# A two-layer transformer kernel: softmax sums over GpSimd's pair sums in the first attention layer, and four groups of value products in a row in the second

## The chip, the cores and the metric

One core of a Trainium2 chip runs the whole program. The metric is the time of one execution on the device in microseconds (us). Three runs of the kernel before are given, and one further execution that the hardware profiler recorded.

## What is computed

The reference has two layers over x of 16 batches, 256 tokens and width 128 (float32). Each layer normalises x, runs an attention of 16 heads of width 8, and multiplies its result by a gate before it is added to x. The first layer's attention has a bias table over the relative position; the second is causal and mixes in an identity and a uniform matrix. The gates come from a mixture of experts (first layer) and from a low-rank linear layer (second).

```python
def _L0_attn_ref(...):
    ...
    scores = jnp.einsum('bhtd,bhsd->bhts', q, k) / np.sqrt(D_HEAD)
    scores = scores + _rpe_bias(T, w1_rpe, b1_rpe, w2_rpe, b2_rpe)[None]
    attn = jax.nn.softmax(scores, axis=-1)
    out = jnp.einsum('bhts,bhsd->bhtd', attn, v)
    ...
x = x + s * g
...
def _L1_attn_ref(...):
    ...
    attn = jax.nn.softmax(scores, axis=-1)
    ...
    new_attn = resid_gain * attn + skip_gain * eye[None, None] - centre_gain * uniform[None, None]
    out = jnp.einsum('bhqk,bhkd->bhqd', new_attn, v)
    ...
```

The change touches the two attentions alone, and there the product of the softmax's numerators with the values and with ones (the row sums by which the result is divided).

## The kernel before

The function `attention` builds both attention layers. It is written as a software pipeline by hand: the function `pipeline` (line 585) runs one body per step and engine, for steps −1 to 17, the first of them written out, then rounds of three steps in a hardware loop, then the rest written out. In step k the kernel makes the first pass over batch k (all scores with queries on partitions, for the row maxima), the second pass over batch k − 1 (the scores once more with keys on partitions, and their exponentials), the values of batches k − 1 and k − 2, and the queries and keys of batch k + 1. LOOP (line 1025) is the first step inside the loop, 3 in both layers, with 4 rounds. From step 3 on the first layer gives two small jobs to GpSimd that VectorE does before (the residues of queries and keys, `rest_one` and `rest_two`, and the parts of the maxima, `parts_gpsimd`).

A pass is cut in units. The first layer has 8 units a batch, each four heads by 256 queries by one half (128) of the keys; units 2i and 2i + 1 are the two key halves of the same four heads. The second layer has 6 units, since half of the square is masked: four of 256 columns a head and two of 128. The class `Units` writes the order down: A0 A1 A2 B0 A3 B1 ... A7 B5 B6 B7 for the first layer, where A is a unit of the first pass and B one of the second; the units share three slots of PSUM in turn (`slot_free` waits until the slot's last reader is done).

In the first layer a B unit goes from TensorE (line 1413) to VectorE (`add_bias`, line 1188, adds the bias table and writes probs) to ScalarE (line 1323, the exponential, in place) and back to TensorE (`values`, line 1428). `values` multiplies unit j with the values (vpad) into the first half of the PSUM tile od, and for the first layer with ones (onespad) into its second half: two groups of four matmuls in float32, which the chip runs as eight, one head in each 32-column strip. Units 0 and 1 are multiplied behind B3, 2 and 3 behind B5, 4 and 5 behind B7, 6 and 7 in the next step behind A0 (`last_values`, line 1463). When the last is done, `divide` (line 1192) takes the reciprocal of the sums (line 1198) and multiplies (line 1203). At a step's end TensorE transposes the parts of the row maxima (line 1512) once GpSimd has made them (lines 1137 to 1143, after the last maximum, line 1178); ScalarE copies them, and a DMA lays them as rows beside the queries, where the next step's second pass reads them.

In the second layer the sums are made otherwise already: GpSimd adds the two key parts of the same heads (`add_tiles`, line 1128, four adds a batch), and TensorE multiplies the four results with ones (`sums`, line 1447, in the next step at position 4). Values 0 and 1 are multiplied behind B3, 2 and 3 behind B5, then comes the transpose of the maxima (line 1512), then in the next step, ahead of its first unit, values 4 and 5. GpSimd's adds wait for values 4 and 5, and its residues stand behind the adds in its queue; their results go through DRAM (parts_d) and are loaded as the stacks qs and ks, for which the next step's first unit waits.

```python
                for what in range(2 if layer == 0 else 1):
                    for n, h in enumerate(heads):
                        i, q = h // 4, h % 4
                        lhs = vpad[:, b, 4 * c + q, 32 * i:32 * i + 32] if what == 0 else onespad[:, i, :]
...
                    if kind == "B" and j >= 3 and j % 2 and s.has(-1):
                        values(s, -1, j - 3)
                        values(s, -1, j - 2)
```

Of the kernel before, what the change touches and what calls it, by code (L numbers as in the profile page):

```python
# [21 lines left out]
ALU = mybir.AluOpType  # L22
# [8 lines left out]
B, T, D = 16, 256, 128  # L31
# [948 lines left out]
def attention(nc, v, layer):  # L980
# [3 lines left out]
    NU = U.count  # L984
# [7 lines left out]
    od = ps[:, 6, :]  # L992
    misc = ps[:, 7, :]

    def sem(name):
        return v.sem(f"l{layer}_{name}")
# [4 lines left out]
    pv_done = sem("pv_done")  # L1001
    if layer:
        added = sem("added")
        sum_done = sem("sum_done")
    qk_full, v_full = sem("qk_full"), sem("v_full")
# [13 lines left out]
    else:  # L1019
        e_full, e_evac, shaped = sem("e_full"), sem("e_evac"), sem("shaped")  # L1020
        fin_done = sem("fin")
        out_st = [sem(f"out_st{i}") for i in range(3)]
    STACK_DMAS = 2
    PROJECT = 10 if layer else 11
    GROUPS = 4
    LOOP = 3

# [25 lines left out]
    def emit(eng, body):  # L1053
        pipeline(eng, body, -1, LOOP, 4, B + 1, 3, B)

    with nc.Block() as block:
# [65 lines left out]
        def add_tiles(pool, s, g):  # L1122
# [5 lines left out]
            nc.gpsimd.tensor_tensor(later, later, second, ALU.add).then_inc(added, 1)  # L1128

        def parts_gpsimd(pool, s):  # L1130

            m = mx[:, s.buf()].rearrange("p t h -> p h t")
            nothing = onespad[:].rearrange("p a b -> p (a b)")[:, 8:8 + 2 * H].rearrange("p (h t) -> p h t", t=2)
            n = 4 * s.n()
            pool.wait_ge(used["A"], NU * (s.n() + 1))
            pool.wait_ge(mt_full, s.n(-1) + 1)
            nc.gpsimd.tensor_tensor(m3[:, 0], m, nothing, ALU.add).then_inc(max_parts, 1)
            pool.wait_ge(max_parts, n + 1)
            nc.gpsimd.tensor_tensor(mres[:], m, m3[:, 0], ALU.subtract).then_inc(max_parts, 1)
            pool.wait_ge(max_parts, n + 2)  # L1140
            nc.gpsimd.tensor_tensor(m3[:, 1], mres[:], nothing, ALU.add).then_inc(max_parts, 1)
            pool.wait_ge(max_parts, n + 3)
            nc.gpsimd.tensor_tensor(m3[:, 2], mres[:], m3[:, 1], ALU.subtract).then_inc(max_parts, 1)

        @block.gpsimd
        def _(pool):
# [14 lines left out]
            def body(s):  # L1161
                if layer and s.has(-2):
                    for g in range(GROUPS):
                        add_tiles(pool, s, g)
                if s.has(1) and (layer or s.k >= LOOP):
                    rest_one(pool, nc.gpsimd, s)
                    rest_two(pool, nc.gpsimd, s)
                if layer == 0 and s.has() and s.k >= LOOP:
                    parts_gpsimd(pool, s)

            emit(pool, body)

        @block.vector
        def _(dve):
# [7 lines left out]
            def add_bias(s, j, slot):  # L1182
# [3 lines left out]
                if s.has(-2):  # L1186
                    dve.wait_ge(pv_done, NU * s.n(-2) + j + 1)
                nc.vector.tensor_tensor(probs[:, j, :].rearrange("p (h n) -> p h n", n=T),  # L1188
# [3 lines left out]
            def divide(s):  # L1192

                if layer == 0:
                    dve.wait_ge(pv_done, NU * (s.n(-2) + 1))
                else:
                    dve.wait_ge(sum_done, GROUPS * (s.n(-2) + 1))
                nc.vector.reciprocal(rden[:], od[:, T:2 * T]).then_inc(rd_done, 1)  # L1198
# [54 lines left out]
            def body(s):  # L1253
# [3 lines left out]
                for pos, (kind, j) in enumerate(U.order):  # L1257
                    if layer == 0 and pos == 1 and s.has(-2):
                        divide(s)
                    if U.exists(s.k, kind):  # L1260
                        (maximum if kind == "A" else add_bias if layer == 0 else lambda *a: None)(s, j, U.slot(s.k, pos))
                    if kind == "A" and j == NU - 1 and s.has() and (layer or s.k < LOOP):
                        maximum_parts(s)
# [4 lines left out]
                    if layer == 0 and s.has(1):  # L1268
                        if pos == 1 and s.k < LOOP and s.k != 0:
                            rest_one(dve, nc.vector, s)  # L1270
                        if pos == 4 and s.k < LOOP and s.k != 0:
                            rest_two(dve, nc.vector, s)
# [88 lines left out]
        def _(pe):  # L1361
# [66 lines left out]
            def values(s, d, j):  # L1428
# [8 lines left out]
                t0 = 0 if w == T else P  # L1437
                for what in range(2 if layer == 0 else 1):
                    for n, h in enumerate(heads):
# [6 lines left out]

            def sums(s, g):

                pe.wait_ge(added, GROUPS * s.n(-2) + g + 1)
                for q in range(4):  # L1450
                    mm = nc.tensor.matmul(od[32 * q:32 * q + 32, T:2 * T], onespad[:, g, :], probs[:, g, T * q:T * q + T],  # L1451
                                          start=False, stop=(g == GROUPS - 1), skip_group_check=True)
                mm.then_inc(sum_done, 1)
# [8 lines left out]
            def body(s):  # L1462
                def last_values():
                    if s.has(-2):
                        values(s, -2, NU - 2)
                        values(s, -2, NU - 1)

# [4 lines left out]
                for pos, (kind, j) in enumerate(U.order):  # L1472
# [28 lines left out]
                    if U.exists(s.k, kind):  # L1501
                        (first_pass if kind == "A" else second_pass)(s, pos, j)
                    if kind == "B" and j >= 3 and j % 2 and s.has(-1):
                        values(s, -1, j - 3)
                        values(s, -1, j - 2)
                    if layer and pos == 4 and s.has(-2):
                        for g in range(GROUPS):
                            sums(s, g)
                if s.has():
# [59 lines left out]
```

## Time and profile before

| | us |
|---|---|
| median of three runs | 1062.07 |
| lowest and highest | 1054.4, 1064.04 |
| the profiled execution | 1061.93 |
| its span, first to last instruction | 1060.1 |
| TensorE's mean granted clock, share of full | 0.934 |
| busy: TensorE, VectorE, ScalarE, GpSimd | 870.7, 732.3, 458.8, 393.1 |
| the first layer's steps (about) | 107 to 492 of the span |
| the second layer's steps (about) | 758 to 1058 |

In the views PE is TensorE, PEld its weight loads, DVE VectorE, ACT ScalarE, POOL GpSimd, and SPq, ACTq the queues that issue DMAs. A timeline row has the start, the time, the engine, the line of the kernel, the operation, what it writes and reads with partitions by elements, how many instructions the row merges, and in brackets how long the engine stood idle before it and what ended that. Matmuls are pipelined, so a PE row's time overlaps the next row's; starts are what to compare. The granted clock is a share of full speed, 1.00 being 2.4 GHz and 0.50 being 1.2 GHz.

### The profile page before, as it was taken

The numbers are of one execution on the slowest core, as the hardware profiler recorded it, in microseconds if no ns is written. First come the engines' busy times: TensorE is split into PE (matmuls) and PEld (weight loads), VectorE is DVE, ScalarE is ACT, GpSimd is POOL, SyncE is SP. The second block draws the span as 40 slices with busy tenths as digits, with TensorE's granted clock in tenths as the row PEclk, the third lists the DMA queues.
The fourth block names the chain that finished last, engine by engine and source line by source line (L and its number), as shares of the span: only waits on it lengthen the run. The fifth ranks groups of instructions, "written<-read, shape, count | busy, mean of one in ns | idle before, by whom it ended". The sixth has DMA issues, their size and how long they took to land. (4 is left out here: it accounts for less than half of the span.)

```text
span 1060.1 us, 22714 instructions
## 1 busy us (share of the span) xinstructions
PE 870.7 (82%) x7813; PEld 548.8 (52%) x7814; DVE 732.3 (69%) x1177; ACT 458.8 (43%) x808; POOL 393.1 (37%) x421
## 2 busy tenths in 40 slices
PE   0884876999999999987999999225399999999986
PEld 0742443555555555543555555124266667676763
DVE  6564776998999998985655555275366677777763
ACT  1251343545445545443333333158155455555542
POOL 7007772111111111100677767472133435353432
PEclk9996897999999999997999999756799999999998
DMA  4697441432233332212111211230535353534420
GB/s 133 210 157 170 106 114 35 89 74 61 61 75 73 82 71 60 62 67 76 49 55 53 57 55 52 76 103 1 119 92 103 82 113 88 111 93 103 95 43 11
DMA packets 105528, 88.21 MB, mean 83 GB/s; under 512 B 12566, under 2 KB 97498, under 8 KB 102410
## 3 DMA queue, kind: packets, MB, share of 16 engines
q1 hardware_dynamic: 96780, 76.54, 31.6%
q0 software_dynamic: 4352, 8.99, 2.8%
q10 hardware_dynamic: 4352, 2.10, 0.9%
q8 instruction: 28, 0.46, 0.2%
q14 instruction: 16, 0.12, 0.0%
HBM read 45.69 MB, written 41.11 MB: 82 GB/s over the span
## 5 line engine op out<-in xcount | busy, mean ns | idle before, releaser
L1178 DVE TENSOR_REDUCE mx<-ps 128x4 f32<-128x1024 f32 (+1 forms) x224 | 269.7, 1218 | 108.8 <-PE ps L1393 75.7
L1323 ACT ACTIVATE probs<-probs 128x1024 f32<-128x1024 f32 x128 | 135.3, 1057 | 168.3 <-DVE probs L1188 165.8
L1188 DVE TENSOR_TENSOR probs<-ps,tabB 128x1024 f32<-128x1024 f32 x128 | 152.5, 1214 | 3.8 <-PE ps L1413 3.8
L1328 ACT ACTIVATE probs<-ps 128x1024 f32<-128x1024 f32 x96 | 96.5, 1024 | 96.2 <-PE ps L1451 38.7
L1442 PE MATMUL ps<-probs,vpad 128*32 128x256 f32 (+1 forms) x2048 | 134.7, 364 | 2.6 <-ACT probs L1323 1.1
L1128 POOL TENSOR_TENSOR probs<-probs 128x512 f32<-128x512 f32 x64 | 78.9, 1264 | 139.9 <-PE ps L1442 139.9
L1385 PE MATMUL ps<-tabA,eyeb 128*128 128x512 bf16 x256 | 100.5, 393 | 29.9 <-DVE probs L1188 18.0
L1387 PE MATMUL ps<-ks,qs 96*128 96x256 bf16 x512 | 100.3, 277 | 0.0
L1413 PE MATMUL ps<-qs,ks 99*128 99x256 bf16 x512 | 76.2, 278 | 16.8 <-DVE mx L1178 11.4
L1115 POOL TENSOR_TENSOR qkr<-qkf,qk 128x512 f32<-128x512 f32 x28 | 32.4, 1155 | 142.9 <-ACT qk L1295 142.9
L669 PE MATMUL ps<-qs,probs 128*128 x144 | 81.6, 649 | 1.4
L1198 DVE RECIPROCAL rden<-ps 128x256 f32<-128x256 f32 x32 | 56.2, 1756 | 38.3 <-PE ps L1451 26.7
L730 DVE TENSOR_SCALAR probs<-ps 128x256 f32<-128x256 f32 x72 | 30.6, 425 | 74.1 <-PE ps L671 74.0
L1442 PE MATMUL ps<-probs,onespad 128*32 128x256 f32 x1024 | 81.5, 391 | 0.0
L763 POOL TENSOR_TENSOR probs<-probs 128x256 f32<-128x256 f32 x72 | 53.4, 742 | 70.9 <-ACT probs L717 61.6
L766 POOL DMA_INDIRECT mixed<-probs x72 | 72.5, 1007 | 12.0 <-issue 11.7
L1442 PEld LDWEIGHTS ps<-probs,vpad 128*32 128x32 f32 x2048 | 51.9, 110 | 45.7 <-issue 17.9
L1387 PEld LDWEIGHTS ps<-ks,qs 96*128 96x128 bf16 x512 | 51.4, 100 | 36.8 <-issue 3.5
L1156 POOL DMA_INDIRECT slots_in<-rows,place x64 | 62.4, 975 | 19.7 <-issue 18.9
L1413 PEld LDWEIGHTS ps<-qs,ks 99*128 99x128 bf16 x512 | 45.3, 98 | 42.1 <-DVE mx L1178 27.3
L711 ACT ACTIVATE probs<-ps 128x256 f32<-128x256 f32 x72 | 27.7, 384 | 87.8 <-PE ps L681 87.8
L1120 POOL TENSOR_TENSOR qk<-qkr,qk 128x512 bf16<-128x512 f32 x28 | 32.3, 1154 | 68.6 <-ACT qk L1299 68.6
(227 smaller groups left out, 1606.1 us busy)
## 6 DMA issues: line engine op xcount, KB each, us to landing
parts_d<-qk SPq DMA_DIRECT2D x64, 192.0 KB, 2.3
qs<-parts_d SPq DMA_DIRECT2D x32, 384.0 KB, 4.8
ks<-parts_d SPq DMA_DIRECT2D x32, 384.0 KB, 6.6
parts_d<-qk SPq DMA_DIRECT2D x64, 128.0 KB, 1.9
slots_in<-probs SPq DMA_DIRECT2D x1, 4680.0 KB
probs<-slots_in SPq DMA_DIRECT2D x72, 65.0 KB, 1.8
parts_d<-qk SPq DMA_DIRECT2D x64, 64.0 KB, 1.6
probs<-mixed SPq DMA_DIRECT2D x16, 256.0 KB, 3.2
```

The costliest lines, as they stand in the source:

```text
L669: nc.tensor.matmul(ps[:, b, :], xgT[:, b, :], wgu[:, bass.ds(e, 1), :].rearrange("p a n -> p (a n)"), start=True, stop=False)
L766: nc.gpsimd.indirect_dma_start(v.mixed[:, :], bass.IndirectOffsetOnAxis(ap=rows[:, b:b + 1], axis=0), yo[:, b % 4, :], None).then_inc(y_st ...
L1128: nc.gpsimd.tensor_tensor(later, later, second, ALU.add).then_inc(added, 1)
L1156: nc.gpsimd.indirect_dma_start(v.slots_in[:, :], bass.IndirectOffsetOnAxis(ap=v.place[:, k, t:t + 1], axis=0), v.rows[:, t, :], None).then ...
L1178: nc.vector.tensor_reduce(mx[:, s.buf(), t, heads[0]:heads[-1] + 1], ring[:, slot].rearrange("p (h n) -> p h n", n=w), AX.X, ALU.max).then ...
L1188: nc.vector.tensor_tensor(probs[:, j, :].rearrange("p (h n) -> p h n", n=T), ring[:, slot].rearrange("p (h n) -> p h n", n=T), v.tabB[:, h ...
L1323: nc.scalar.activation(probs[:, j, :], probs[:, j, :], ACT.Exp).then_inc(exp_done, 1)
L1328: nc.scalar.activation(probs[:, j, :], ring[:, slot], ACT.Exp).then_inc(exp_done, 1)
L1385: nc.tensor.matmul(o[:, T * n:T * n + 2 * T], eyeb[:], v.tabA[:, h:h + 2, off:off + T], start=True, stop=False, skip_group_check=True)
L1387: mm = nc.tensor.matmul(at, q, ks[0:MROW, b, h, :], start=False, stop=True, skip_group_check=True)
L1413: mm = nc.tensor.matmul(at, k, qs[0:MROW + PARTS, b, h, :], start=(n % 2 == 0), stop=True, skip_group_check=True)
L1442: mm = nc.tensor.matmul(od[32 * q:32 * q + 32, T * what + t0:T * what + T], lhs, probs[:, j, w * n:w * n + w], start=(j == 0 and what == 0 ...
```

## The change

In the first layer, from batch 2 on (EARLY = 2), units 0 to 5 are no longer multiplied with ones. GpSimd adds units 2g and 2g + 1 after their values are multiplied (`add_chunks`, g from 0 to 2, 1024 columns each), and TensorE multiplies the sum with ones (`sums`): g = 0 behind values 2 and 3, g = 1 behind values 4 and 5, g = 2 behind values 6 and 7 in the next step. Units 6 and 7 keep their own sums. `divide` and `add_bias` wait for the new sums. LOOP becomes 6, so that six steps from 0 on are written out ahead of the loop, which has three rounds; OWN keeps GpSimd's other jobs from step 3 on. In the second layer LATE = 2 moves values 2 and 3 from behind B5 to the next step's start, ahead of values 4 and 5.

```diff
+    added, sum_done = sem("added"), sem("sum_done")
...
+    LATE = 2 if layer else 6
     PROJECT = 10 if layer else 11
-    GROUPS = 4
-    LOOP = 3
+    GROUPS = 4 if layer else 3
+    LOOP = 3 if layer else 6
+    OWN = 3
+    EARLY = 0 if layer else 2
+
+    def early(s, d):
+
+        return s.k + d < EARLY
...
-        pipeline(eng, body, -1, LOOP, 4, B + 1, 3, B)
+        pipeline(eng, body, -1, LOOP, (B - 1 - LOOP) // 3, B + 1, 3, B)
...
+        def add_chunks(pool, s, g):
+
+            if early(s, -1):
+                return
+            pool.wait_ge(pv_done, NU * s.n(-1) + 2 * g + 2)
+            nc.gpsimd.tensor_tensor(probs[:, 2 * g, :], probs[:, 2 * g, :], probs[:, 2 * g + 1, :], ALU.add).then_inc(added, 1)
...
-                if s.has(1) and (layer or s.k >= LOOP):
+                if s.has(1) and (layer or s.k >= OWN):
                     rest_one(pool, nc.gpsimd, s)
                     rest_two(pool, nc.gpsimd, s)
-                if layer == 0 and s.has() and s.k >= LOOP:
+                if layer == 0 and s.has(-1):
+                    add_chunks(pool, s, 0)
+                if layer == 0 and s.has() and s.k >= OWN:
                     parts_gpsimd(pool, s)
+                if layer == 0 and s.has(-1):
+                    add_chunks(pool, s, 1)
+                    add_chunks(pool, s, 2)
...
                 if s.has(-2):
-                    dve.wait_ge(pv_done, NU * s.n(-2) + j + 1)
+                    if j >= 2 * GROUPS or early(s, -2):
+                        dve.wait_ge(pv_done, NU * s.n(-2) + j + 1)
+                    elif j % 2:
+                        dve.wait_ge(added, GROUPS * s.n(-2 - EARLY) + j // 2 + 1)
+                    else:
+                        dve.wait_ge(sum_done, GROUPS * s.n(-2 - EARLY) + j // 2 + 1)
...
                     dve.wait_ge(pv_done, NU * (s.n(-2) + 1))
-                else:
-                    dve.wait_ge(sum_done, GROUPS * (s.n(-2) + 1))
+                if not early(s, -2):
+                    dve.wait_ge(sum_done, GROUPS * (s.n(-2 - EARLY) + 1))
...
-                for what in range(2 if layer == 0 else 1):
+                for what in range(2 if layer == 0 and (j >= 2 * GROUPS or early(s, d)) else 1):
...
-            def sums(s, g):
-
-                pe.wait_ge(added, GROUPS * s.n(-2) + g + 1)
+            def sums(s, d, g):
+
+                if early(s, d):
+                    return
+                pe.wait_ge(added, GROUPS * s.n(d - EARLY) + g + 1)
+                at = g if layer else 2 * g
                 for q in range(4):
-                    mm = nc.tensor.matmul(od[32 * q:32 * q + 32, T:2 * T], onespad[:, g, :], probs[:, g, T * q:T * q + T],
+                    mm = nc.tensor.matmul(od[32 * q:32 * q + 32, T:2 * T], onespad[:, g, :], probs[:, at, T * q:T * q + T],
                                           start=False, stop=(g == GROUPS - 1), skip_group_check=True)
...
-                        values(s, -2, NU - 2)
-                        values(s, -2, NU - 1)
+                        for j in range(LATE, NU):
+                            values(s, -2, j)
+                        if layer == 0:
+                            sums(s, -2, GROUPS - 1)
...
-                    if kind == "B" and j >= 3 and j % 2 and s.has(-1):
+                    if kind == "B" and j >= 3 and j % 2 and j - 2 < LATE and s.has(-1):
                         values(s, -1, j - 3)
                         values(s, -1, j - 2)
+                        if layer == 0 and j >= 5:
+                            sums(s, -1, (j - 5) // 2)
```

The order of instructions on GpSimd in one step of the first layer, before, in the loop (lines 1115 and 1120 are `rest_one` and `rest_two`, 1137 to 1143 the parts of the maxima):

```order
L1115 TENSOR_TENSOR qkr<-qkf,qk 128x512
L1120 TENSOR_TENSOR qk<-qkr,qk 128x2x256
L1135 REGISTER_ALU
L1137 TENSOR_TENSOR m<-mx,onespad 128x32
L1138 ISA
L1139 TENSOR_TENSOR mres<-mx,m 128x32
L1140 REGISTER_ALU
L1141 TENSOR_TENSOR m<-mres,onespad 128x32
L1142 REGISTER_ALU
L1143 TENSOR_TENSOR m<-mres,m 128x32
```

and after, in a step written out, where nothing stands between them (1140 is the new add, 1149 to 1155 are the parts):

```order
L1120 TENSOR_TENSOR qkr<-qkf,qk 128x512
L1125 TENSOR_TENSOR qk<-qkr,qk 128x2x256
L1140 TENSOR_TENSOR probs<-probs 128x1024
L1149 TENSOR_TENSOR m<-mx,onespad 128x32
L1151 TENSOR_TENSOR mres<-mx,m 128x32
L1153 TENSOR_TENSOR m<-mres,onespad 128x32
L1155 TENSOR_TENSOR m<-mres,m 128x32
L1140 TENSOR_TENSOR probs<-probs 128x1024 x2
```

One add of 1024 columns stands ahead of the parts, two behind them.

On TensorE, the first layer's end of a step and start of the next, inside the loop, before (from unit B7, line 1413, over the values and sums of units 4 and 5, line 1442, to the transpose, line 1512):

```order
L1413 MATMUL ps<-qs,ks 128x256 x4
L1442 MATMUL ps<-probs,vpad 32x256 x4
L1442 MATMUL ps<-probs,onespad 32x256 x4
L1436 REGISTER_ALU
L1442 MATMUL ps<-probs,vpad 32x256 x4
L1442 MATMUL ps<-probs,onespad 32x256 x4
L1511 REGISTER_ALU
L1512 MATMUL ps<-eyeb,m 96x128
L1385 MATMUL ps<-tabA,eyeb 128x512
```

and after, where line 1435 is the unit, 1464 the values, 1476 the new sums and 1541 the transpose:

```order
L1435 MATMUL ps<-qs,ks 128x256 x4
L1464 MATMUL ps<-probs,vpad 32x256 x4
L1458 REGISTER_ALU
L1464 MATMUL ps<-probs,vpad 32x256 x4
L1473 REGISTER_ALU
L1476 MATMUL ps<-probs,onespad 32x256 x4
L1540 REGISTER_ALU
L1541 MATMUL ps<-eyeb,m 96x128
L1407 MATMUL ps<-tabA,eyeb 128x512
```

Both groups of ones are gone, and one over the added pair of units 2 and 3 stands between the values and the transpose.

On TensorE, the second layer's end of a step, inside the loop, before (from the last scores, line 1424, to the next step's first unit, line 1391):

```order
L1424 MATMUL ps<-qs,ks 128x128 x4
L1442 MATMUL ps<-probs,vpad 32x256 x4
L1436 REGISTER_ALU
L1442 MATMUL ps<-probs,vpad 32x256 x4
L1511 REGISTER_ALU
L1512 MATMUL ps<-eyeb,m 96x128
L1436 REGISTER_ALU
L1442 MATMUL ps<-probs,vpad 32x128 x8
L1436 REGISTER_ALU
L1442 MATMUL ps<-probs,vpad 32x128 x8
L1391 MATMUL ps<-maskA,eyeb 128x2x128
```

and after:

```order
L1446 MATMUL ps<-qs,ks 128x128 x4
L1540 REGISTER_ALU
L1541 MATMUL ps<-eyeb,m 96x128
L1464 MATMUL ps<-probs,vpad 32x256 x4
L1458 REGISTER_ALU
L1464 MATMUL ps<-probs,vpad 32x256 x4
L1458 REGISTER_ALU
L1464 MATMUL ps<-probs,vpad 32x128 x8
L1458 REGISTER_ALU
L1464 MATMUL ps<-probs,vpad 32x128 x8
L1413 MATMUL ps<-maskA,eyeb 128x2x128
```

The transpose moved ahead of the values of units 2 and 3; nothing else moved.

## Rows read from the trace of the kernel before

**Rows 1.** Busy time by stretch: length, PE, PEld, DVE, ACT, POOL, clock, DMA.

```profile
175.59:448.49 272.90, 256.81 (x2653) 149.34 (x2654) 249.56 (x229) 134.91 (x192) 39.75 (x72) 1.00 0.32 71
334.85:357.56 22.71, 21.39 (x222) 12.46 (x223) 20.80 (x20) 11.24 (x16) 3.32 (x6) 1.00 0.31 70
476.00:480.20 4.20, 4.20 (x36) 2.30 (x29) 1.77 (x2) 2.71 (x3) 0.00 (x0) 0.50 1.05 354
```

**Rows 2.** Timeline of DVE, end of step 10, and step 15's reciprocal.

```profile
347.40 1.23 DVE L1178 TENSOR_REDUCE mx<-ps 128x4 f32<-128x1024 f32 x1 [0.15 <-PE ps L1387]
...
350.00 1.22 DVE L1178 TENSOR_REDUCE mx<-ps 128x4 f32<-128x1024 f32 x1
351.13 3.48 DVE L1188 TENSOR_TENSOR probs<-ps,tabB 128x1024 f32<-128x1024 f32 x3
355.66 1.23 DVE L1178 TENSOR_REDUCE mx<-ps 128x4 f32<-128x1024 f32 x1 [1.05 <-PE ps L1387]
357.56 1.76 DVE L1198 RECIPROCAL rden<-ps 128x256 f32<-128x256 f32 x1 [0.67 <-PE ps L1442]
...
448.49 1.76 DVE L1198 RECIPROCAL rden<-ps 128x256 f32<-128x256 f32 x1 [0.67 <-PE ps L1442]
```

**Rows 3.** Timeline of PE at the same step's end.

```profile
352.33 0.64 PE L1442 MATMUL ps<-probs,vpad 128*32 128x256 f32 x8
...
353.49 0.64 PE L1442 MATMUL ps<-probs,vpad 128*32 128x256 f32 x8
353.95 0.61 PE L1442 MATMUL ps<-probs,onespad 128*32 128x256 f32 x8
354.49 0.26 PE L1512 MATMUL ps<-eyeb,m 128*96 128x128 bf16 x1
354.59 0.38 PE L1385 MATMUL ps<-tabA,eyeb 128*128 128x512 bf16 x1
...
356.44 0.61 PE L1442 MATMUL ps<-probs,vpad 128*32 128x256 f32 x8
356.87 0.61 PE L1442 MATMUL ps<-probs,onespad 128*32 128x256 f32 x8
```

**Rows 4.** Timeline of ACT and POOL at the same step's end.

```profile
351.30 0.26 POOL L1137 TENSOR_TENSOR m<-mx,onespad 128x32 bf16<-128x32 f32 x1 [8.00 <-DVE mx L1178]
...
352.29 0.24 POOL L1143 TENSOR_TENSOR m<-mres,m 128x32 bf16<-128x32 f32 x1
...
352.38 3.32 ACT L1323 ACTIVATE probs<-probs 128x1024 f32<-128x1024 f32 x3 [1.54 <-DVE probs L1188]
```

**Rows 5.** POOL's adds elsewhere: a group by line (mean ns), a line's minimum/median/maximum.

```profile
L763 POOL TENSOR_TENSOR probs<-probs 128x256 f32<-128x256 f32 x72 | 53.4, 742 | 70.9 <-ACT probs L717 61.6 <-DVE probs L739 8.1
...
L824 POOL TENSOR_TENSOR probs<-probs x8: 1254/1262/1707, 686.5 to 716.4; 128x512 f32<-128x512 f32 x8
```

**Rows 6.** Timeline between the layers: POOL's adds, one that ACT waits for.

```profile
686.48 1.25 POOL L824 TENSOR_TENSOR probs<-probs 128x512 f32<-128x512 f32 x1 [11.43 <-DMA probs<-mixed]
687.76 0.63 ACT L884 ACTIVATE probs<-probs 128x512 f32<-128x512 f32 x1 [17.67 <-POOL probs L824]
...
693.22 1.71 POOL L828 TENSOR_TENSOR probs<-probs 128x512 f32<-128x512 f32 x1
```

**Rows 7.** Timeline of DVE and POOL in the first layer, step 14.

```profile
432.44 1.21 DVE L1188 TENSOR_TENSOR probs<-ps,tabB 128x1024 f32<-128x1024 f32 x1
...
433.07 1.16 POOL L1120 TENSOR_TENSOR qk<-qkr,qk 128x512 bf16<-128x512 f32 x1 [3.53 <-ACT qk L1299]
```

**Rows 8.** Timeline of PE in step 16, the first layer's last second pass.

```profile
472.51 1.65 PE L1413 MATMUL ps<-qs,ks 99*128 99x256 bf16 x12 [2.04 <-DMA qs<-mT]
```

**Rows 9.** Timeline of DVE and PE, second layer, end of a step.

```profile
889.42 0.19 DVE L1233 TENSOR_TENSOR m<-mres,m 128x32 bf16<-128x32 f32 x1
...
890.41 1.07 PE L1442 MATMUL ps<-probs,vpad 128*32 128x256 f32 x16
...
891.41 0.26 PE L1512 MATMUL ps<-eyeb,m 128*96 128x128 bf16 x1
891.60 1.08 PE L1442 MATMUL ps<-probs,vpad 128*32 128x128 f32 x32
```

**Rows 10.** Waits in the second layer: us in total, times, longest us.

```profile
PE ps L1391 <- DMA ks<-parts_d: 19.3, 12, 11.6
```

More of the change, by code:

```diff
@@ L1001, in attention @@
     pv_done = sem("pv_done")
-    if layer:
-        added = sem("added")
-        sum_done = sem("sum_done")
+    added, sum_done = sem("added"), sem("sum_done")
     qk_full, v_full = sem("qk_full"), sem("v_full")
@@ L1261, in body @@
                         (maximum if kind == "A" else add_bias if layer == 0 else lambda *a: None)(s, j, U.slot(s.k, pos))
-                    if kind == "A" and j == NU - 1 and s.has() and (layer or s.k < LOOP):
+                    if kind == "A" and j == NU - 1 and s.has() and (layer or s.k < OWN):
                         maximum_parts(s)
@@ L1268, in body @@
                     if layer == 0 and s.has(1):
-                        if pos == 1 and s.k < LOOP and s.k != 0:
+                        if pos == 1 and s.k < OWN and s.k != 0:
                             rest_one(dve, nc.vector, s)
-                        if pos == 4 and s.k < LOOP and s.k != 0:
+                        if pos == 4 and s.k < OWN and s.k != 0:
                             rest_two(dve, nc.vector, s)
@@ L1502, in body @@
                         (first_pass if kind == "A" else second_pass)(s, pos, j)
-                    if kind == "B" and j >= 3 and j % 2 and s.has(-1):
+                    if kind == "B" and j >= 3 and j % 2 and j - 2 < LATE and s.has(-1):
                         values(s, -1, j - 3)
                         values(s, -1, j - 2)
+                        if layer == 0 and j >= 5:
+                            sums(s, -1, (j - 5) // 2)
                     if layer and pos == 4 and s.has(-2):
                         for g in range(GROUPS):
-                            sums(s, g)
+                            sums(s, -2, g)
                 if s.has():
```

## The prediction

> **What bounds the kernel now.** I read the table of busy time by stretch first. In the first layer's even part, from the reciprocal of step 3 (175.59) to that of step 15 (448.49), twelve steps take 272.90 us, 22.74 each; DVE is busy for 249.56 of them and TensorE, at a granted clock of 1.00, for 256.81 [rows 1]. Two engines that full leave little: DVE lacks 23.3 us, 1.9 a step. So the second view is DVE's timeline over one step, where the reader is to see the three places at which DVE waits: 0.15 us before one maximum, 1.05 us before the first maximum of the next batch, 0.67 us before the reciprocal [rows 2]. Elsewhere its instructions follow one another every 1.13 us. DVE's own work sets the step, and the end of the step, where PE is late, adds the rest.
>
> The third view is PE's timeline at that end [rows 3]. I call the value products of units 4 to 7 v4 to v7, each with its own sums (onespad) o4 to o7, the transpose of the maxima M, the first scores of the next batch A0. The order is v4 o4 v5 o5 M A0 v6 o6 v7 o7, and the next group starts 0.43 to 0.46 us after the one before. v5 starts at 353.49, when ScalarE is done with the first of three exponentials from 352.38 on, that of unit 5 (a third of 3.32 us later, 353.49) [rows 4]. The reciprocal starts 0.69 us after o7 [rows 2, 3].
>
> **The change part by part.**
>
> *PE's saving in the first layer.* From batch 2 on, six groups of sums per batch go (0.43 us each) and three come: 1.3 us less for PE in a step. It counts only where DVE waits for PE. The pair v0, v1 early in the step gets 0.87 us shorter; that covers the 0.15 us that DVE waits behind it [rows 2]: −0.15 us a step.
>
> *Where the new sums stand.* Call them s0, s1, s2. s0 follows v2, v3 and its input was added long before (GpSimd idles 8.00 us ahead of the parts of the maxima [rows 4]). s1 follows v5, where o5 stood: M and A0 are behind it in PE's queue. s2 follows o7, and the reciprocal waits for it. v6 and v7 keep their sums.
>
> *The wait for s1.* GpSimd's queue holds add 0, then the four parts of the maxima, then add 1 and add 2. The parts wait for the last maximum, which ends at 351.22 (350.00 plus 1.22); they run from 351.30, the last from 352.29 for 0.24, to 352.53 [rows 2, 4]. Add 1 could have run earlier by its data but stands behind them. It starts at some 352.58.
>
> Its length is not in the trace at 1024 columns. Adds of two float32 inputs take 742 ns (mean) for 256 columns and 1262 (median) for 512 [rows 5]: 2.03 ns a column, so 1262 plus 512 of them is 2.30 us; I take 2.28. Bounds: not under the 1.25 us of half its size [rows 6]; not over two of the longest such adds beside DVE, 2 times 1.71, 3.42 [rows 6]. It ends at 354.86. A waiting engine starts some 0.03 us after a GpSimd add (686.48 plus 1.25 against 687.76 [rows 6]): s1 at 354.89, where o5 started at 353.95. So M and A0 are 0.94 us later, and so is everything behind them.
>
> *s2.* Add 2 runs from 354.86 to 357.14. PE comes to s2 at 356.87 plus 0.94 plus 0.43, 358.24, so that add is hidden, and s2 itself is not: 0.43 us more ahead of the reciprocal, which starts 1.37 us later. Behind it DVE runs without a wait, as now; no other wait of the change is late there (add_bias waits for sums of the batch before, done a step earlier or at this step's start). The step: 22.74 plus 0.94 plus 0.43 less 0.15 is 23.96, 1.22 us longer. Twelve steps have this end, from that of step 3 to that of step 14: +14.6 us. Bounds by the add alone: at 1.25 us s1 stands where o5 stood and a step costs 0.28, +3.4; at 3.42 it is 2.08 plus 0.43 less 0.15, 2.36, +28.
>
> *A rule on GpSimd beside DVE.* Where both run on tiles of SBUF, the trace shows GpSimd's 512-column add at 1.71 instead of 1.25 us [rows 6]. In the first layer it shows none of that: GpSimd's 1.16 us from 433.07 lies half beside an add_bias that keeps its 1.21 [rows 7]. The Trainium skill ("SBUF — State Buffer", section "Who interferes with whom") says that a DVE instruction with two SBUF inputs blocks a GpSimd one that reads SBUF, while one with a single SBUF input does not. By that rule the add keeps 2.28 us, since DVE reads PSUM and at most one SBUF tile here; the collision stays as a rival.
>
> *The last steps of the layer.* The second pass of the last batch waits 2.04 us for the rows that M makes, at 472.51 [rows 8]; M is 0.94 less 0.15 later, +0.8. Behind it PE runs at a granted clock of 0.50 [rows 1], where each group costs twice 0.43, and v0, v1 lose two of these, −1.7, of which I count −1.4, since the slow stretch then lasts over the next scores. Together −0.6; bounds −1.5 to +1.
>
> *Six steps written out.* Step 15 stands outside the loop already, and DVE waits 0.67 us for its reciprocal at 448.49 as in the loop [rows 2]. The mean of the twelve steps, 22.74, is 0.03 above a step inside one turn, 22.71 [rows 1]: turns cost 0.4 us in all, and one of four goes. I take 0, bounds −0.4 and +1 (three more steps of code to bring in, which no row prices).
>
> *The second layer.* Before: scores, v2 v3, M, v4 v5, A0; after: scores, M, v2 to v5, A0. The products are the same. M stands at 891.41, 1.00 us after v2's start, though the two groups need 0.87: the change from these products to M costs 0.13, and the change to them as much at most; one such pair goes, some 0.2 us a step [rows 9]. M's inputs come in time (DVE's last part ends at 889.61, the scores give PE free at 890.41 [rows 9]), and v2 no longer covers a late one. But A0 waits for the load of ks in twelve places, 19.3 us in all, 11.6 of it the longest, before the even part [rows 10]. That load starts from GpSimd's adds, which start behind v4, and v4 moves only 0.2. Where the load sets the step, half or none of the 0.2 is left: 15 steps by −0.1, −1.5; bounds 0 and 15 by −0.2, −3; beyond them, +1 if M now and then stalls PE with v2 behind it, and rival 2.
>
> **Sum.** Against the profiled execution (1061.93 us, 1.83 of it around its span of 1060.1): +14.6 − 0.6 + 0 − 1.5 = +12.5, so 1074.4. The median of the runs shown is 1062.07, 0.14 higher; the difference is nothing here. One per cent, about what a measurement of this kernel can tell from no change, is 10.6 us: 1072.7.
>
> **The rivals.**
>
> 1. *The add is short, s1 is not late.* If it took 1.4 us or less (352.58 to 353.95), the first layer would cost 12 times 0.28 less 0.6, +2.8: 1063.2. For it: GpSimd is idle most of the layer. Against: the two sizes that the trace has.
>
> 2. *The second layer gives back what the first costs (not slower).* Place: A0 behind the load of ks. If the longer run of products hid that wait, the 7.7 us of it past the first would go with 15 times 0.2: −10.7 in place of −1.5, 1065.2. It decides from 0.2 us a step on, up to 0.7. Against: nothing in the load's own chain starts over 0.2 us earlier. Together with rival 1 it gives 1054.0; faster by over 1% (under 1051.4) would take more than both.
>
> 3. *The adds collide with DVE.* At 1.71 for 1.26 the add takes 3.1 us, 0.82 more, twelve times: 1084.2.
>
> 4. *The clock falls.* PE idles a further 0.9 us in each step, and behind the wait of 2.04 us at 472.51 it ran at half clock [rows 1, 8]. If M to s2 (354.49 to 357.73 by rows 3, 3.2 us) ran so in every step, 12 times 3.2 more, 1113. Against: the 1.3 us that PE idles in a step now (272.90 less 256.81, by twelve) come with a clock of 1.00 [rows 1].
>
> **How the numbers follow.** Forecast 0.66 (1069 to 1080 for itself: the add 2.0 to 2.6 us, the second layer 0 to −3); rival 1 0.10; rival 2 0.08 and both together 0.04; rival 3 0.08; rival 4 0.04. Low end 1063, which takes in rivals 1 and 2 alone; high end 1084, rival 3's edge; 0.04 is left out below and some 0.08 above. About 0.7 of the forecast and rivals 3 and 4 lie above 1072.7: slower 0.58. Faster by over 1%, for what I have not seen: 0.03. Within 1%: 0.39.
>
> **What would show it.** Right: add 1 at 2.2 to 2.4 us starting 0.05 us behind the parts; PE idle some 0.9 us ahead of s1 with GpSimd as its releaser; DVE's waits at the step's end 2.0 and 1.1 us in place of 1.05 and 0.67, the 0.15 gone; the step at 23.9 to 24.0; the second layer within 3 us of now. Wrong: s1 following v5 without a wait, DVE's add_bias over 1.21 us beside the adds, a granted clock under 0.99 in the even part, or second-layer steps over 0.3 us shorter.

## The result and the profile after

The changed kernel takes 1078.43 us (median of 10 runs, 1069.81 to 1082.83), the kernel before 1058.73 us (10 runs). The ratio, that of the means (1077.55 and 1059.03 us), is 1.0175, 95% interval 1.0142 to 1.0208: slower by 18.5 us. Here and below a ratio counts executions in the fast state alone, which leaves out two of the kernel with one pair added (1095 and 1699 us) and one of the kernel before (1071 us). Forecast were +12.5 us and 1074.4 us, in a range from 1063 to 1084.

The profiled execution took 1083.14 us, 21.2 more than that of before (1061.93). The starts of the reciprocals divide both spans; they are read from VectorE's timelines.

| stretch | before, us | after, us | difference |
|---|---|---|---|
| start to the reciprocal of step 3 | 175.59 | 179.63 | +4.0 |
| even part, twelve steps | 272.90 | 289.23 | +16.3 |
| last steps of the first layer | 40.37 | 39.87 | −0.5 |
| from there to the second layer's first reciprocal | 302.72 | 304.10 | +1.4 |
| second layer, first to last reciprocal | 260.15 | 259.63 | −0.5 |
| the rest, with what lies around the span | 10.20 | 10.68 | +0.5 |

Most of it, 16.3 us, lies in the even part. Busy time there by stretch (length, PE, PEld, DVE, ACT, POOL, granted clock, DMA), with two single steps and two pieces of the second of them:

```profile
179.63:468.86 289.23, 250.93 (x2365) 136.63 (x2366) 248.44 (x228) 136.50 (x192) 123.90 (x108) 0.99 0.31 67
...
371.39:395.35 23.96, 20.82 (x198) 11.39 (x199) 20.70 (x19) 11.46 (x16) 10.33 (x9) 1.00 0.31 67
395.35:421.02 25.67, 22.41 (x198) 11.81 (x199) 20.70 (x19) 11.35 (x16) 10.31 (x9) 0.93 0.28 62
412.00:416.00 4.00, 2.11 (x29) 0.57 (x27) 2.96 (x3) 3.12 (x3) 3.78 (x5) 1.00 0.00 0
416.00:422.00 6.00, 6.00 (x52) 3.02 (x53) 2.21 (x2) 0.62 (x3) 1.59 (x1) 0.72 0.02 4
```

Against [rows 1] DVE's work is the same (248.44 for 249.56 us) and TensorE's is 5.9 us less, yet the stretch is 16.3 us longer: both engines wait. Eleven steps take 23.88 to 24.10 us, mean 23.96; the one from 395.35 takes 25.67. DVE at the end of a step, after:

```profile
339.58 3.48 DVE L1210 TENSOR_TENSOR probs<-ps,tabB 128x1024 f32<-128x1024 f32 x3
345.18 1.23 DVE L1195 TENSOR_REDUCE mx<-ps 128x4 f32<-128x1024 f32 x1 [2.12 <-PE ps L1409]
347.51 1.76 DVE L1220 RECIPROCAL rden<-ps 128x256 f32<-128x256 f32 x1 [1.10 <-PE ps L1476]
```

The two waits are 2.12 and 1.10 us where [rows 2] has 1.05 and 0.67, and the wait of 0.15 us early in the step is gone. PE at the same end:

```profile
341.94 0.64 PE L1464 MATMUL ps<-probs,vpad 128*32 128x256 f32 x8 [1.03 <-ACT probs L1345]
343.45 0.64 PE L1476 MATMUL ps<-probs,onespad 128*32 128x256 f32 x8 [0.87 <-POOL probs L1140]
344.01 0.26 PE L1541 MATMUL ps<-eyeb,m 128*96 128x128 bf16 x1
344.11 0.38 PE L1407 MATMUL ps<-tabA,eyeb 128*128 128x512 bf16 x1
...
346.40 0.61 PE L1464 MATMUL ps<-probs,onespad 128*32 128x256 f32 x8
346.83 0.61 PE L1476 MATMUL ps<-probs,onespad 128*32 128x256 f32 x8
```

From v5 to the transpose it is 2.07 us (341.94 to 344.01), where [rows 3] has 1.00. Between them s1 (343.45) waits for GpSimd, whose add 1 and add 2 start 0.20 us behind the start of the last part of the maxima:

```profile
340.82 0.24 POOL L1155 TENSOR_TENSOR m<-mres,m 128x32 bf16<-128x32 f32 x1
341.02 4.70 POOL L1140 TENSOR_TENSOR probs<-probs 128x1024 f32<-128x1024 f32 x2
```

Add 1 alone ends at some 343.37, half of 4.70 behind 341.02. The groups of instructions by line, shapes kept apart, give the adds' mean and that of add_bias (last number before the second bar, ns):

```profile
L1210 DVE TENSOR_TENSOR probs<-ps,tabB 128x1024 f32<-128x1024 f32 x128 | 152.6, 1214 | 2.2 <-PE ps L1435 2.2
...
L1140 POOL TENSOR_TENSOR probs<-probs 128x1024 f32<-128x1024 f32 x42 | 98.8, 2366 | 50.2 <-PE ps L1464 50.2
```

An add takes 2366 ns, beside an add_bias that keeps its 1.21 us [rows 7]. In the second layer PE's waits show where the shorter products went (us in total, times, longest):

```profile
PE ps L1413 <- DMA ks<-parts_d: 23.0, 15, 11.7
```

It was 19.3 us in 12 places [rows 10]: PE comes to the load sooner and waits longer.

The 4.0 us ahead of the even part lie at a place that the prediction does not look at. There GpSimd stores rows into slots_in with 32 small transfers, waits until they have landed, and only then starts its second round (two copies and 32 more). After, from POOL's and SP's timelines:

```profile
119.42 0.32 SPq L1084 DMA_DIRECT2D qs<-parts_d  x1
...
119.83 0.97 POOL L1168 DMA_INDIRECT slots_in<-rows,place  x1 [0.30 <-issue]
126.71 0.24 POOL L1164 COPY rows<-rowid 128x32 f32<-128x32 f32 x1 [5.91 <-DMA slots_in<-rows,place]
```

And before:

```profile
119.86 0.97 POOL L1156 DMA_INDIRECT slots_in<-rows,place  x1 [0.30 <-issue]
122.73 0.24 POOL L1152 COPY rows<-rowid 128x32 f32<-128x32 f32 x1 [1.91 <-DMA slots_in<-rows,place]
...
120.71 0.32 SPq L1079 DMA_DIRECT2D qs<-parts_d  x1
```

The last of the 32 is issued at the same time in both (119.83, 119.86). SyncE's load of the stacks, 384 KB each for qs and ks, starts 0.41 us ahead of it after, 0.85 us behind it before, and GpSimd waits 4.0 us longer for the stores where the load is ahead.

### The profile page after: what moved, and what is told of

It reads as the page before. It is cut to its first block and busy times, and to the rows that moved or that the text cites. A ratio compares the mean times of both kernels' runs of the same rounds, so it can differ in the third digit from the quotient of the medians.

```text
span 1081.3 us, 22009 instructions
## 1 busy us (share of the span) xinstructions
PE 859.5 (79%) x7477; PEld 535.6 (50%) x7478; DVE 732.3 (68%) x1177; ACT 458.3 (42%) x808; POOL 490.7 (45%) x463
## 5 line engine op out<-in xcount | busy, mean ns | idle before, releaser
L1464 PE MATMUL ps<-probs,vpad 128*32 128x256 f32 (+1 forms) x2048 | 128.1, 367 | 15.4 <-ACT probs L1345 14.8
L1140 POOL TENSOR_TENSOR probs<-probs 128x1024 f32<-128x1024 f32 x42 | 98.8, 2366 | 50.2 <-PE ps L1464 50.2
L1435 PE MATMUL ps<-qs,ks 99*128 99x256 bf16 x512 | 79.1, 280 | 22.5 <-DVE mx L1195 16.1
L1120 POOL TENSOR_TENSOR qkr<-qkf,qk 128x512 f32<-128x512 f32 x28 | 32.3, 1155 | 110.9 <-ACT qk L1317 110.9
L1476 PE MATMUL ps<-probs,onespad 128*32 128x256 f32 x848 | 59.6, 394 | 13.2 <-POOL probs L1140 10.5
```

Of the source, the lines that this page charges most:

```text
L1140: nc.gpsimd.tensor_tensor(probs[:, 2 * g, :], probs[:, 2 * g, :], probs[:, 2 * g + 1, :], ALU.add).then_inc(added, 1)
L1435: mm = nc.tensor.matmul(at, k, qs[0:MROW + PARTS, b, h, :], start=(n % 2 == 0), stop=True, skip_group_check=True)
L1464: mm = nc.tensor.matmul(od[32 * q:32 * q + 32, T * what + t0:T * what + T], lhs, probs[:, j, w * n:w * n + w], start=(j == 0 and what == 0 ...
```

## The experiments

The theory: add 1 stands behind the parts of the maxima in GpSimd's queue, s1 therefore waits in PE's, and the transpose and A0 behind s1 are late. The rivals: the adds cost by running at all (beside DVE), the code written out costs, the second layer's order costs, the clock.

### The second layer's part alone

```diff
-                        values(s, -2, NU - 2)
-                        values(s, -2, NU - 1)
+                        for j in range(2 if layer else NU - 2, NU):
+                            values(s, -2, j)
...
-                    if kind == "B" and j >= 3 and j % 2 and s.has(-1):
+                    if kind == "B" and j >= 3 and j % 2 and (layer == 0 or j == 3) and s.has(-1):
```

> Only the second layer's part of the change, on the kernel before (values of units 2 to 5 in a row behind the transpose of the maxima). If my term for it holds: 0 to 3 us under the kernel before, ratio 0.997 to 1.000, the step's transpose some 1 us earlier and the first unit of the next step 0.1 to 0.2 us earlier. Rival (the second layer is where the extra 6 us over my forecast come from): ratio 1.003 to 1.008, with TensorE waiting at the transpose or longer for the load of ks.

Measured: ratio 1.0003 [0.9972, 1.0033]; from the first to the last reciprocal of the second layer 256.37 us. That stretch is no measure of 3 us: in the next run, which leaves the second layer as it was before, it is 256.37 as well, in the profile of before 260.15. The part is worth nothing that can be told from zero. In a step of its trace M starts 0.23 us behind the last scores (884.40 behind 884.17), where it was 1.31 us before (891.41 behind 890.10). A0 follows these scores by 2.70 us in both, as PE now waits for ks:

```profile
886.87 0.28 PE L1391 MATMUL ps<-maskA,eyeb 128*128 128x256 bf16 x1 [0.38 <-DMA ks<-parts_d]
```

### The code written out alone

```diff
-    LOOP = 3
+    LOOP = 3 if layer else 6
+    OWN = 3
```

with the uses of LOOP and the count of rounds as in the change, and no sums moved.

> Only the six steps written out in the first layer (LOOP = 6, OWN = 3), nothing else changed. My term: 0, between -0.4 and +1 us, ratio 1.000, steps of 22.7 us as before. Rival (more code to bring in slows the start of the first layer, which began its even part 4 us later in the changed kernel): ratio 1.003 to 1.005, with GpSimd's second pair of copies some 4 us later, at 126 to 127 us.

Measured: ratio 1.0009 [0.9979, 1.0038], even part 272.82 us against 272.90. Writing the steps out costs nothing that can be told from zero.

### Add 1 ahead of the parts in GpSimd's queue

```diff
                 if layer == 0 and s.has(-1):
                     add_chunks(pool, s, 0)
+                    add_chunks(pool, s, 1)
                 if layer == 0 and s.has() and s.k >= OWN:
                     parts_gpsimd(pool, s)
                 if layer == 0 and s.has(-1):
-                    add_chunks(pool, s, 1)
                     add_chunks(pool, s, 2)
```

> The changed kernel with GpSimd's add of units 2 and 3 ahead of the parts of the maxima in its queue. Theory (the parts ahead of that add hold the sums behind unit 5, and with them the transpose and the next first unit): the add runs from the end of unit 3's values, the parts behind it end about when unit 5's values do, the sums start without a wait, the step goes from 24.1 to some 23.1 us, and 11 of the changed kernel's 18 us go: ratio to the kernel before 1.005 to 1.009. Rival (the adds cost by running at all, through SBUF or the clock): ratio stays at 1.014 to 1.021.

Measured: ratio 1.0035 [1.0011, 1.006], below the range expected by the theory and far from the rival's. GpSimd in that run:

```profile
330.45 2.37 POOL L1140 TENSOR_TENSOR probs<-probs 128x1024 f32<-128x1024 f32 x1 [2.16 <-PE ps L1464]
...
333.76 0.24 POOL L1155 TENSOR_TENSOR m<-mres,m 128x32 bf16<-128x32 f32 x1
334.28 2.37 POOL L1140 TENSOR_TENSOR probs<-probs 128x1024 f32<-128x1024 f32 x1 [0.28 <-PE ps L1464]
```

and PE:

```profile
333.53 0.64 PE L1464 MATMUL ps<-probs,vpad 128*32 128x256 f32 x8 [1.04 <-ACT probs L1345]
333.99 0.61 PE L1476 MATMUL ps<-probs,onespad 128*32 128x256 f32 x8
334.53 0.26 PE L1541 MATMUL ps<-eyeb,m 128*96 128x128 bf16 x1
```

s1 follows v5 by 0.46 us without a wait, the transpose comes 1.00 us behind v5 as in [rows 3], and DVE's wait ahead of the next maximum is 1.05 again. A step takes 22.94 us (275.32 by twelve). The same adds, in the same number and as long, now cost 0.2 us a step instead of 1.2.

### s1 behind the next step's first scores

Here the adds keep their places, and s1 alone moves: behind A0, so that neither the transpose nor A0 stands behind its wait.

```diff
+                        if layer == 0:
+                            sums(s, -2, 1)
...
-                        if layer == 0 and j >= 5:
-                            sums(s, -1, (j - 5) // 2)
+                        if layer == 0 and j == 5:
+                            sums(s, -1, 0)
```

> The changed kernel with the sums over units 2 and 3 moved on TensorE from behind unit 5's values, ahead of the transpose, to behind the next step's first unit. Theory: nothing waits for the add any more; the transpose and the next first unit come 0.43 us earlier than in the kernel before, but six groups instead of four stand ahead of the reciprocal, so the step is 0.28 us longer than before (23.0), ratio 1.001 to 1.004. Rival (adds cost by running at all): ratio 1.014 to 1.021.

Measured: ratio 1.0037 [1.0012, 1.0063], as the theory expected; a step takes 22.97 us (275.61 by twelve). DVE at a step's end:

```profile
335.53 1.22 DVE L1195 TENSOR_REDUCE mx<-ps 128x4 f32<-128x1024 f32 x1 [0.62 <-PE ps L1409]
338.35 1.76 DVE L1220 RECIPROCAL rden<-ps 128x256 f32<-128x256 f32 x1 [1.60 <-PE ps L1476]
```

The maximum comes 0.43 us sooner than in [rows 2], the reciprocal pays for s1 and s2. Two edits that have only the removal of this wait in common, one on GpSimd, one on PE, give the same step.

### The changed kernel again

> The changed kernel once more, unedited. If the 4 us that its profile showed ahead of the even part (GpSimd waits 5.91 us instead of 1.91 us for its first 32 stores of slots_in) and the one step end of twelve at half clock belong to the change, they stand here again: that wait over 4 us, the first reciprocal of the even part at 178 to 181, one or two steps of 25 us or more, even part 288 to 291 us, ratio 1.0142 to 1.0208. If they are chance: a wait of 1.9 to 2.4 us, the first reciprocal near 175.6, steps all at 23.9 to 24.1 us, and a ratio of 1.012 to 1.015.

Measured: ratio 1.0179 [1.0145, 1.0214]. Neither expectation holds whole. The stores: GpSimd waits 1.92 us, and the even part begins at 174.25, so the 4 us of the first profile do not come in every execution of the changed kernel. The even part: 289.25 us, again eleven steps of 23.88 to 24.10 and one, this time the first, of 25.53, in which the clock falls (busy time by stretch):

```profile
174.25:463.50 289.25, 250.85 (x2365) 136.31 (x2366) 248.42 (x229) 136.55 (x192) 123.99 (x108) 0.99 0.31 67
194.00:200.50 6.50, 6.43 (x59) 3.08 (x60) 1.95 (x2) 1.43 (x3) 2.32 (x2) 0.74 0.03 6
```

A second such step lies behind the even part (step 16, 24.77 instead of 23.08 us), so the last steps of the layer take 41.64 us here.

### The wait made longer

```diff
+            if g == 1:
+                if s.k > EARLY + 1:
+                    pool.wait_ge(extra, s.n(-1 - EARLY))
+                nc.gpsimd.tensor_tensor(cum[:], v.onesT[:], v.onesT[:], ALU.add).then_inc(extra, 1)
             pool.wait_ge(pv_done, NU * s.n(-1) + 2 * g + 2)
```

> The changed kernel with one more add on GpSimd, 128x256 of constants that nobody reads, between the parts of the maxima and add 1 in every step from batch 2 on; the result is not touched. Its price is 742 ns by the rows of such adds. If the wait for add 1 is on the path, microsecond for microsecond: a step of 24.7 to 24.9 us instead of 24.05, VectorE's wait before the next maximum 0.74 us longer, twelve steps +9 us, ratio 0.008 above the changed kernel's in the same comparison (some 1.022 to 1.030 against before). If it is not: the step stays at 24.05. If the longer wait also brings the clock down: several steps of 26 us or more with a granted clock under 0.8 at their ends, and a ratio of 1.035 or more.

Measured: ratio 1.0305 [1.0259, 1.0351], above the range of the first expectation and below that of the third, as both happen. GpSimd:

```profile
368.32 0.24 POOL L1161 TENSOR_TENSOR m<-mres,m 128x32 bf16<-128x32 f32 x1
368.52 0.61 POOL L1144 TENSOR_TENSOR cum<-onesT 128x256 f32<-128x256 f32 x1
369.10 4.67 POOL L1146 TENSOR_TENSOR probs<-probs 128x1024 f32<-128x1024 f32 x2
```

The extra add takes 0.61 us, not 0.742, and moves add 1 by 0.58. Seven steps take 24.51 to 24.67, mean 24.58, which is 0.62 above 23.96: microsecond for microsecond. The other five take 26.04 to 26.08. PE in one of the five:

```profile
369.53 0.64 PE L1470 MATMUL ps<-probs,vpad 128*32 128x256 f32 x8 [1.04 <-ACT probs L1351]
371.52 0.64 PE L1482 MATMUL ps<-probs,onespad 128*32 128x256 f32 x8 [1.35 <-POOL probs L1146]
372.08 0.26 PE L1547 MATMUL ps<-eyeb,m 128*96 128x128 bf16 x1
...
373.77 1.08 PE L1470 MATMUL ps<-probs,vpad 128*32 128x256 f32 x8
374.62 1.08 PE L1470 MATMUL ps<-probs,onespad 128*32 128x256 f32 x8
```

and busy time by stretch, one end without a fall and this one:

```profile
346.00:352.00 6.00, 4.93 (x60) 2.75 (x61) 2.21 (x3) 1.71 (x4) 3.33 (x2) 1.00 0.02 4
370.90:377.30 6.40, 5.78 (x56) 2.63 (x57) 1.31 (x2) 1.41 (x3) 2.87 (x2) 0.73 0.02 4
```

Behind the wait the groups start 0.85 us apart (373.77, 374.62) instead of 0.43: the clock stands at 1.2 GHz for some 3 us and returns. The end at 346 had the same two waits (1.04 and 1.43 us) and kept its clock, so the wait does not decide the fall; with the longer wait it came in five of twelve step ends, with the shorter in one.

### The load of the stacks held back

```diff
                                                      v.rows[:, t, :], None).then_inc(sorted_in, 16)
+                    if k == 0:
+                        for i in range(4):
+                            nc.gpsimd.memset(cum[:, 64 * i:64 * i + 64], 0.0).then_inc(issued, 1)
...
+                if layer == 0 and s.k == 1:
+                    sp.wait_ge(issued, 4)
                 for a, stack in ((0, qs), (1, ks)):
                     sp.dma_start(stack[0:QROWS, b]
```

> The changed kernel, with SyncE's load of the stacks for batch 2 (one load, in step 1) held until GpSimd has issued the last of its first 32 stores and four short memsets behind it, so that the load starts some 1 us behind that last issue instead of 0.4 us ahead of it. If the stores land late because the load is in front of them: GpSimd's wait ahead of its second pair of copies falls from 4.7 to 6.1 us to 1.9 to 2.6 us, the first reciprocal of the even part comes 2 to 4 us earlier than in the changed kernel, ratio 0.002 to 0.004 lower than the changed kernel's in the same comparison. If the load has nothing to do with it: the wait stays over 4 us.

Measured: ratio 1.0125 [1.0091, 1.0159]. The load starts at 117.96, 1.46 us behind the last store's issue (116.50), and GpSimd waits:

```profile
117.45 0.43 POOL L1177 MEMSET cum<- 128x64 f32 x4
118.92 0.24 POOL L1168 COPY rows<-rowid 128x32 f32<-128x32 f32 x1 [1.04 <-DMA slots_in<-rows,place]
```

From the last issue to the copy it is 2.42 us, against 6.88 (119.83 to 126.71) in the first profile of the changed kernel and 2.90 (119.80 to 122.70) in the repeated one; the four memsets fill a part of this time, so the wait alone reads too short. The ratio is 0.0054 below that of the changed kernel in the same comparison, more than the 0.002 to 0.004 expected.

What late stores cost is read from the last issue to the reciprocal of step 3: 58.96 to 59.85 us in the three profiles in which they are late (the changed kernel's first and the two with add 1 or s1 moved), 54.10 to 56.12 in the nine others, so some 4 us where they come. The gain of this run is not traced to them, though. Its profiled execution is 7.5 us shorter than the repeated one of the changed kernel (1071.98 and 1079.52), in which the stores were not late either: its even part begins 2.3 us earlier, but its last store was issued 3.3 us earlier already; its last steps of the layer are 2.1 us shorter (one fall of the clock fewer), and its second layer, which the hold does not touch, 4.1 us; the rest is 1.0 us longer.

### One pair added alone

```diff
-    GROUPS = 4 if layer else 3
+    GROUPS = 4 if layer else 1
...
-                if layer == 0 and s.has(-1):
-                    add_chunks(pool, s, 1)
-                    add_chunks(pool, s, 2)
```

and s0 alone of the new sums on PE. Its add stands ahead of the parts, its sum behind v3.

> The changed kernel with the first pair alone added by GpSimd (units 0 and 1, whose add stands ahead of the parts of the maxima); units 2 to 7 keep their own sums, so that no sum waits for GpSimd at the step's end. If the only gain of the change in the first layer is the 0.15 us that VectorE waits behind the early values: a step of 22.55 to 22.65 us against 22.74 before, twelve steps -1 to -2 us, ratio 0.996 to 1.000, beyond what is measurable for most runs. If less work on TensorE is worth more than that (0.43 us a step): 22.3 a step, ratio 0.994 or less. If even this pair costs: over 22.8 a step, ratio 1.002 or more.

Measured: ratio 0.9957 [0.993, 0.9984], median 1054.3 us: 0.4% faster than the kernel before. DVE at a step's end:

```profile
323.44 3.47 DVE L1207 TENSOR_TENSOR probs<-ps,tabB 128x1024 f32<-128x1024 f32 x3
327.97 1.22 DVE L1192 TENSOR_REDUCE mx<-ps 128x4 f32<-128x1024 f32 x1 [1.05 <-PE ps L1406]
329.86 1.76 DVE L1217 RECIPROCAL rden<-ps 128x256 f32<-128x256 f32 x1 [0.67 <-PE ps L1461]
```

Both waits are those of [rows 2], the 0.15 us is gone, and a step takes 22.51 us (270.07 by twelve), 0.23 less than before, a little more than expected. The wait that is gone is 0.15 of it; the rest goes with DVE's own busy time, 248.42 us over the twelve steps where it was 249.56 [rows 1], for a reason that stays open. The 0.43 us that PE saves in a step do not come back whole, as the rival had it. In the even part that is 2.8 us of the 4.6 that the ratio stands for.

### The hold on the kernel before, and with one pair added

The same hold on the load, put into the kernel before:

> The kernel before with the same hold on SyncE's load of the stacks for batch 2 as in the run of the changed kernel with that load later, and nothing else. If the load in front of the stores costs the kernel before as well in part of its executions (its profiles so far show a wait of 1.9 to 2.3 us, its timed runs spread over 12 us), and the hold takes that out: ratio 0.994 to 0.998, a wait of 1.0 to 1.6 us at GpSimd's second pair of copies, less spread. If the hold only helps where the load would come early, and it does not in the kernel before: 0.999 to 1.001. If the changed kernel's gain of 0.005 from the hold came from elsewhere (its second layer was 4 us shorter in that profile): a second layer of 256 to 260 us here too, whatever the hold does, and a ratio within 0.002 of 1.

Measured: ratio 0.9982 [0.996, 1.0005]; from the last store's issue to the copy 2.34 us, where it was 2.87 before (a wait of 0.95 us, with the memsets ahead of it); second layer 257.12 us. The ratio lies between the first two expectations, and is not to be told from no gain. The third is met, a second layer of 256 to 260 us and a ratio within 0.002 of 1: that the hold is what made the changed kernel faster is not shown. With one pair added:

> The kernel that adds the first pair alone (0.9957 of before when run alone) with the hold on the load of the stacks for batch 2. If the two are independent and both hold: 0.991 to 0.995. If the hold gives nothing here: 0.994 to 0.998. Even part 22.5 us a step in both cases, 270.1 us; tail of the first layer near 37.9 us.

Measured: ratio 0.9945 [0.9918, 0.9972], 1053.0 us, even part 270.08, last steps of the layer 39.45 us instead of the 37.9 expected. The ratio lies in both ranges, and the interval covers that of one pair alone for the most part; whether the hold adds to it stays open.

## Why the prediction was right, and where it missed

*The mechanism, s1 behind the parts of the maxima.* Right, and shown: two ways of taking the wait out bring the step from 23.96 to 22.94 and 22.97 us, and 0.6 us put ahead of add 1 adds 0.62.

*The size of the even part.* The forecast step was 23.96; the eleven undisturbed steps have a mean of 23.96. That the two agree to the hundredth is luck in part, as the terms offset each other. The add takes 2.366 us instead of 2.28; DVE's first wait grew by 1.07 in the step shown, not 0.94; and the step loses 0.23 where 0.15 was counted, as the run with one pair suggests. s2 cost its 0.43 (1.10 for 0.67).

*Rival 4, the clock.* This step of the prediction missed. The clock was priced as falling in every step or in none. It fell in one of twelve step ends in each of the three profiles with a wait of some 0.8 us for s1, in five of twelve with 1.4 us, and in none of twelve in each of the eight others (the kernel before among them). One fall costs 1.4 to 1.7 us, not the 3.2 of the rival. The prediction also counted PE's idle time too low: 0.9 us more in a step, where it went from 1.32 (22.71 less 21.39 [rows 1]) to 3.14 us (23.96 less 20.82). The sums that are gone leave idle time too, above all ahead of v5, which follows o4 without a gap in [rows 3] and now comes behind a gap of 1.04 us. That gap alone brings no fall in the 24 step ends of the two kernels with add 1 or s1 moved; with the wait for s1 behind it, it sometimes does. This is the first term missing from the sum: +1.7, and another 1.7 where a fall comes in the layer's last steps.

*Rival 3, a collision with DVE.* Ruled out: adds of 2.35 to 2.38 us and an add_bias of 1.21. The Trainium skill ("SBUF — State Buffer", section "Who interferes with whom") lets a DVE instruction with a single SBUF input pass beside GpSimd; the trace agrees with these two numbers.

*Rival 1, a short add.* Ruled out by the 2.366 us. Its price, 0.28 a step, is nevertheless about what remains once the wait is gone: 0.20 and 0.23 us in the two runs without it.

*The second layer.* −1.5 us was forecast, −0.5 read in the profile, nothing measured by the part alone. The step that missed is the half of the 0.2 that was counted, "15 steps by −0.1": nothing of it is left that can be measured. PE's wait for ks takes 18.8 to 19.8 us in the three profiles with the old order and 21.0 to 23.8 in the nine with the new one. Rival 2 is out with it.

*The last steps and the code written out.* −0.6 forecast, −0.5 read; but that stretch varies by 2 us between kernels that are alike in it (40.37 before, 38.08 in the kernel before with the hold), so the agreement may be chance. The credit of 1.4 rests on half clock in the last step, and the clock there is not fixed: that step has a mean granted clock of 0.81 and takes 18.32 us in the one, 1.00 and 16.03 us in the other. The code: 0 forecast, −0.1 us in the even part.

*What the forecast lacks.* 18.5 us were measured, 12.5 forecast. The falls of the clock account for 1.7 to 3.4 of the 6 us, the second layer for about 1. Late stores ahead of the even part (4.0 us in one profile of the changed kernel, none in the other) come on top in part of the executions. They stand in three of the five profiles with all three adds and without the hold, and in none of the four others without it; how often they come in the timed runs is not known. The other 1.6 to 3.3 us may be theirs, which no run here shows.

## What to carry to other kernels

Work given to an idle engine has a price at its place in that engine's queue: look at what stands ahead of it there, and at what stands behind its consumer in the consumer's queue. Here the same three adds cost 1.2 or 0.2 us a step by their order alone. One add by itself, done long before its sum is due, made the step 0.23 us shorter; the other two were not tried by themselves. Ask also whether the work taken away was on the path: three groups of sums, some 1.3 us at the 0.43 of a group, left TensorE in each step, and even without the wait for add 1 the step was no shorter than before.

## What was not expected of the hardware

- The granted clock can fall to 1.2 GHz behind two short gaps with one group of matmuls between them: 1.04 and 0.85 us (granted clock 1.00 from 412 to 416, 0.72 from 416 to 422). Gaps of 1.03 to 1.04 and 0.78 to 0.89 us leave it at 1.00 in the eleven other step ends.
- GpSimd's add of two float32 inputs costs 2.366 us for 1024 columns and 1.264 for 512 (the second layer's adds), 2.15 ns a column; that of 256 columns between other work of GpSimd took 0.61 us, not the 0.742 of its rows elsewhere [rows 5].
- In these profiles GpSimd's small stores land late when the load of 384 KB for qs starts ahead of the last of them or less than half a microsecond behind it. SyncE's issue less the last store's issue, and the time from that store's issue to GpSimd's next copy, in the twelve profiles: −0.41, −0.19 and +0.45 us with 6.88, 7.02 and 5.71; +0.83 to +0.96 (five profiles) with 2.87 to 3.29; +1.46 to +1.48 (the three with the hold) with 2.34 to 2.42; +2.17 with 2.60. The Trainium skill ("DMA: Bandwidth & Descriptors", section "Issuing engines are not separate DMA queues") says that transfers run on the same 16 DMA engines and interleave, whichever engine issued them; the twelve profiles agree with that, as the stores of one engine are late where the load of another comes among them.
